# Issuing the maxima's transfer from ScalarE's queue in a fused attention kernel

**Trace summary.** The page is one execution under the profiler, slowest core; times in us unless marked ns, Lnnn a source line. Parts: engine busy times, 40 slices in busy tenths (PEclk is TensorE's granted clock), DMA queues, the critical chain, the costliest instruction groups (busy, mean ns, idle before and its releaser), DMA issues.

```text
span 470.5 us, 9857 instructions
## 1 busy us (share of the span) xinstructions
PE 387.9 (82%) x3361; PEld 204.9 (44%) x3361; DVE 330.7 (70%) x560; ACT 245.7 (52%) x469; POOL 222.7 (47%) x387
## 2 busy tenths in 40 slices
PE   5807996999699969998696989996999969999712
PEld 5503452545254534455252545453445425453312
DVE  7835772667488757977394769876697739778374
ACT  1320363775376745657273667664576626568410
POOL 9100132633358543763376336763375424556642
PEclk9965597999799988999797999999799979999955
DMA  8276362227321560427132452247042611001000
GB/s 242 59 172 171 90 154 51 71 68 164 86 69 47 134 140 14 123 70 175 30 95 64 122 134 66 72 112 158 2 114 69 163 40 38 13 3 45 3 24 23
DMA packets 31517, 41.09 MB, mean 87 GB/s; under 512 B 4080, under 2 KB 28016, under 8 KB 29168
## 3 DMA queue, kind: packets, MB, share of 16 engines
q1 hardware_dynamic: 31472, 40.48, 35.0%
HBM read 25.40 MB, written 14.68 MB: 85 GB/s over the span
## 4 chain that ended last, share of the span: by engine, by line
PE 61%; DMA 14%; DVE 11%; POOL 5%; issue 5%; ACT 2%; SPq 1%; POOLq 0%; DVEq 0%; ACTq 0%
PE o_ps L599 17%; PE sk_ps L573 14%; PE sq_ps L548 14%; DMA q_stack<-maxT 12%; PE sq_ps L552 5%; DVE neg_max L853 4%; PE misc L492 3%; DMA q_stack<-q_rows 2%; PE misc L515 2%; DVE k_stack L784 1%; PE misc L524 1%; PE misc L504 1%; PE misc L495 1%; POOL r_odd L1210 1%; PE misc L500 1%
## 5 line engine op out<-in xcount | busy, mean ns | idle before, releaser
L853 DVE TENSOR_REDUCE neg_max<-sq_ps 128x2 f32<-128x1024 f32 (+2 forms) x192 | 195.8, 1040 | 95.4 <-PE sq_ps L552 95.4
L749 ACT ACTIVATE probs<-sk_ps 128x512 f32<-128x512 f32 x320 | 185.5, 596 | 130.3 <-PE sk_ps L573 128.3
L573 PE MATMUL sk_ps<-q_stack,k_stack 128*128 128x512 bf16 (+3 forms) x512 | 122.7, 313 | 33.9 <-DMA q_stack<-maxT 29.1
L548 PE MATMUL sq_ps<-k_stack,q_stack 72*128 72x512 bf16 (+3 forms) x512 | 123.2, 321 | 20.6 <-DMA q_stack<-q_rows 13.8
L599 PE MATMUL o_ps<-probs,v_aug 128*32 128x256 f32 (+1 forms) x1536 | 107.9, 370 | 0.4 <-POOL probs L1138 0.4
L1138 POOL TENSOR_SCALAR_AFFINE_SELECT probs<-probs 128x512 f32<-128x512 f32 x64 | 41.2, 643 | 118.1 <-ACT probs L749 118.1
L552 PE MATMUL sq_ps<-neg_mask,ident_bf 128*128 128x128 bf16 (+2 forms) x352 | 90.5, 257 | 0.0
L548 PEld LDWEIGHTS sq_ps<-k_stack,q_stack 72*128 72x128 bf16 x512 | 48.2, 102 | 86.9 <-issue 43.7
L573 PEld LDWEIGHTS sk_ps<-q_stack,k_stack 128*128 128x128 bf16 x512 | 44.7, 100 | 76.3 <-issue 39.5
L599 PEld LDWEIGHTS o_ps<-probs,v_aug 128*32 128x32 f32 x1536 | 33.0, 110 | 41.9 <-issue 33.7
L1098 POOL TENSOR_SCALAR max_parts<-neg_max 128x16 bf16<-128x16 f32 x32 | 6.5, 204 | 75.4 <-DVE neg_max L853 74.7
(11 more groups left out here) (150 smaller groups left out, 423.0 us busy)
## 6 DMA issues: line engine op xcount, KB each, us to landing
k_stack<-k_rows SPq DMA_DIRECT2D x16, 576.0 KB
q_stack<-q_rows SPq DMA_DIRECT2D x48, 192.0 KB
k_rows<-c_parts SPq DMA_DIRECT2D x24, 192.0 KB, 3.2
k_rows<-e_parts SPq DMA_DIRECT2D x24, 192.0 KB, 3.2
xT<-in_xT_dram SPq DMA_DIRECT2D x8, 256.0 KB, 2.8
x_res<-in_x_dram SPq DMA_DIRECT2D x8, 256.0 KB, 3.0
out_dram<-out_sb SPq DMA_DIRECT2D x7, 256.0 KB, 3.7
probs<-in_downT_dram SPq DMA_DIRECT2D x3, 512.0 KB, 5.3
```

The lines of the kernel that those rows point to most:

```text
L548: pe.matmul(bank[:, i * width:(i + 1) * width], q[0:STACK, h, qb * P:(qb + 1) * P], k[0:STACK, h, 0:width], start=(i == 0), stop=False, sk ...
L573: mm = pe.matmul(ps_t[:, col:col + T - kb * P], k[:, h, kb * P:(kb + 1) * P], q[:, h, kb * P:T], start=True, stop=True, skip_group_check=True)
L749: nc.scalar.activation(probs[g % 2][:, s // 2, half:half + T], sk_ps[s % 2][:], ACT.Exp, scale=SCALE).then_inc(exp_ready, 1)
L853: nc.vector.tensor_reduce(dst, src, AX.X, ALU.max, negate=True).then_inc(sq_taken, 1)
```

**Timings so far.**

| | us |
|---|---|
| time before, median of 3 runs (474.17 to 477.15) | 476.75 |
| the profiled execution's own time | 472.26 |
| its span | 470.5 |
| TensorE busy, matmuls | 387.9 (82%) |
| VectorE busy | 330.7 (70%) |
| ScalarE busy | 245.7 (52%) |
| GpSimd busy | 222.7 (47%) |
| share of `q_stack<-maxT` in the chain that ended last | 12% |
| TensorE idle at the key scores until that transfer landed | 29.1 in 8 waits, longest 4.9 |

**Computes.**

```python
q_lat = (x @ Wq_down).reshape(b, t, H, L)        # k_lat, v_lat likewise; H, L = 16, 64
q_c = jnp.einsum('bthl,ld->bhtd', q_lat, Wq_up_c)
q_e = jnp.einsum('bthl,ld->bhtd', q_lat, Wq_up_e)
...
q = jnp.concatenate([q_c, _apply_rope(q_e, cos, sin)], axis=-1)
k = jnp.concatenate([k_c, _apply_rope(k_e, cos, sin)], axis=-1)
scores = jnp.einsum('bhqd,bhkd->bhqk', q, k) * scale
scores = jnp.where(causal[None, None], scores, -jnp.inf)
att = jax.nn.softmax(scores, axis=-1)
y = jnp.einsum('bhqk,bhkd->bhqd', att, v)
...
x = _layernorm(x + y @ Wc)
x = _layernorm(x + ffn(x))     # one 128x128 layer, its input and weight rounded to a 6-bit grid
```

**Patch.** ScalarE issues the transfer of the maxima, one slot after the slot in which it copied them. SyncE's two halves now wait, before each, for a count of the maxima's copies: the first for that of the group before, the second for that of this group.

```diff
                         if is_next(b + 1):
                             write_rotary(b + 1, 1 - par)
-                    if is_group(n + 1):
-                        m_par = (g + 1) % 2
-                        h0 = HG * ((g + 1) % GROUPS)
-                        dst = q_stack[par if g < 3 else 1 - par]
-                        sp.wait_ge(bank_taken["mT"], n + 2)
-                        settle(sp, settled)
-                        reached(sp, max_rows_placed, 16 * (n + 1))
-                        settle(sp, settled)
-                        sp.dma_start(dst[STACK:STACK + PARTS, h0:h0 + HG, :],
-                                     maxT[m_par][:, :]).then_inc(max_rows_placed, 16)
                     if g == 0 and is_next(b + 1):
                         for half in range(2):
+                            sp.wait_ge(bank_taken["mT"], n + 1 + half)
+                            settle(sp, settled)
                             place_half(b + 1, 1 - par, half)
...
                             nc.scalar.activation(maxT[(g + 1) % 2][:, :], mT_ps, ACT.Copy) \
                               .then_inc(bank_taken["mT"], 1)
+                        if (g, s - 2, "mT") in misc_uses() and is_group(n + 1):
+                            h0 = HG * ((g + 1) % GROUPS)
+                            dst = q_stack[par if g < 3 else 1 - par]
+                            act.wait_ge(bank_taken["mT"], n + 2)
+                            reached(act, max_rows_placed, 16 * (n + 1))
+                            act.dma_start(dst[STACK:STACK + PARTS, h0:h0 + HG, :],
+                                          maxT[(g + 1) % 2][:, :]).then_inc(max_rows_placed, 16)
```

**Predicted.** The prediction took the maxima's transfer, queued behind two halves on SyncE, to set TensorE's pace near the end of every second head group. Sum: 476.75 - 38 + 6 = 445 us, between 430 and 466.

**Outcome.** Change in run time: +2.6%.

The changed kernel takes 487.91 us (median of 4 runs, 483.77 to 492.9) against 475.46 us before (4 runs, 471.77 to 477.15). The ratio is 1.0256, with a 95% interval of 1.0191 to 1.0321. The profiled execution's span is 485.6 us at a granted clock of 0.891; before it was 470.5 us at the same clock. The profiled execution of the kernel before took 472.26 us, 3.2 us less than the median, so the spans lie further apart than the medians.

What follows compares the result with a forecast made beforehand.

Steps and rivals of the forecast that it cites:

- It should no longer wait for the large ones in front of it: Maxima's transfer, 7.90 us behind two halves in SyncE's queue, was to escape that wait by moving to another queue.
- The landing of 3.5 us that was forecast: Maxima issued by ScalarE at about 168.1 us were to land about 171.7, 0.7 us after TensorE ran dry.
- The halves themselves go out when they did: SyncE's issue of the next batch's stacks was to keep its time, the first half waiting for written rows, not maxima.
- 7.0 us for each batch, 49 us in all, of which 38 to be had: TensorE's wait for maxima: 4.6 us idle plus 2.4 at low clock, in seven batches; 43 us given back, taken as 38.
- A quarter of 26 us, 6 us, for ScalarE's issues: 32 issues of 0.81 us on half-busy ScalarE, whose exponentials free the key scores' banks; TensorE was to pay 6 us.
- The strongest other side, 490 us: Small packets wait behind the halves' in the DMA engines, nothing gained, half of 26 us paid; slower had chance 0.09.

**Why the prediction was wrong.**

The kernel became 12.4 us slower (475.46 to 487.91 us), where 445 us was forecast. The main cause, worth about half of that, is lost order: SyncE used to send the small transfer of the maxima issued in group 0 of a batch and then the two large halves of the next batch's stacks. In the changed kernel the first half waits only for the previous group's maxima, and in batch 4, which TensorE reaches late, the first half went out 1.7 us ahead of ScalarE's transfer and the second 0.2 us behind it. The maxima landed after 14.96 us, TensorE idled 11.1 us, and this batch took 10.9 of the 15.1 us by which the profiled span grew. Two runs bear it out. With the halves held back until the maxima had landed, the changed kernel took 481.3 us, 6.6 us less, and the batch was 1.4 us longer than before instead of 10.9. With the order reversed in one batch of the kernel before, and nothing on ScalarE's queue, the time rose by 9.1 us, to 484.2 us, through one wait of 15.7 us; the maxima landed 11.12 us after their issue instead of 2.72, but about 7 us of that wait came from SyncE issuing them later, which the changed kernel does not do.

**"It should no longer wait for the large ones in front of it."** That sentence of the prediction, on the small transfer in a queue of its own, is the step that failed, and with it went the whole gain. The prediction took the 7.9 us from issue to landing for a place in SyncE's queue. From ScalarE's empty queue, issued at the same instant, the transfer took 8.14 us in the same batch, and 7.3 to 9.2 us in the other ordinary ones. What was issued earlier went first here, from either queue. The landing of 3.5 us that was forecast came from no row: nothing in the profile before showed two queues at once, and its landing of 2.72 us (issue at 361.99 us) had neither half ahead of it. The Trainium skill, "DMA: Bandwidth & Descriptors", section "Issuing engines are not separate DMA queues", says that transfers of different issuing engines run on the same 16 DMA engines and interleave; the trace agrees in batch 4, where the maxima's packets move mixed with the second half's.

**What a second queue does give.** In batch 4 the maxima's rows, once the first began to move 6.4 us after its issue, passed singly among the second half's 8192-byte packets, 4 to 8 a microsecond, for 7.7 us. The Trainium skill, "DMA: Bandwidth & Descriptors", section "Queues, rings and completion order", has each DMA engine take turns between its queues packet by packet. The mixture of packets from 271.57 us on fits this; by the turns alone the rows should have begun at once, and the delay of 6.4 us before it is in the trace and not in that rule. What causes it stays open. The same page of the Trainium skill, section "Why a DMA increments its semaphore by 16 and not by 1", has a transfer spread over the largest number of engines up to 16 that divides the slowest dimension of both sides. The trace agrees in that each transfer of 48 rows into 3 partitions ends with 3 semaphore writes.

**"The halves themselves go out when they did."** This was wrong in the batch that counted, and the order of the halves and the maxima stood in the sum at nothing. It is true where the written rows come last, as at 160.00 us (before 159.65). In batch 4 the first half went out at 263.47 us (before 265.43), ahead of the maxima, and in batch 0 at 50.09 us (before 60.03). The prediction read only the batch at 160 us, and overlooked that the wait taken away from SyncE had also kept the halves behind the maxima when TensorE is late.

**7.0 us for each batch, 49 us in all, of which 38 to be had.** The prediction counted 4.6 us idle and 2.4 us at a low clock in each of seven batches. The size was right. (The wait comes once in a batch, at one group boundary in four, and not at every second one as the prediction says; its sum has the seven waits right.) With the first half held back until the maxima issued in group 0 had landed, the second until those issued in group 1 had, and ScalarE still the issuer, the wait vanished, the clock rose from 0.891 to 0.936, and the kernel took 439.3 us: 36.5 us below the kernel before (475.8 us beside that run), and 42.0 us below the changed kernel with both halves held back only until the maxima issued in group 0 had landed. The forecast netted 32 us. So the price of the wait was read rightly, and the means of removing it was wrong.

**A quarter of 26 us, 6 us, for ScalarE's issues.** Roughly the right size, by another way. An issue took 0.73 us. The same issues added to the kernel before, with an idle transfer of the same shape, made it 480.1 us for 475.1 (a ratio of 1.0092, between 1.0047 and 1.0136). TensorE hardly waits for ScalarE's exponentials there (1.4 us); the maxima landed later. With issues of 0.31 us, into DRAM, the ratio was 1.0105 (1.0018 to 1.0191, 4 runs). So it is not shown that issue time was paid, and that the term came out about right owes something to luck. With the order restored, 5.5 us stayed as well. So about half of the 12.4 us is the lost order (6.6), and most of the rest probably goes with the second stream of small transfers; how that one acts was not settled.

**The strongest other side, 490 us.** It named the right mechanism for the missing gain, that the small transfer's packets wait behind the halves' whatever the queue, and came within 2 us. But it reached that by paying half of 26 us for ScalarE's issues, and neither it nor the forecast had the lost order in it, so that it came so close is luck. The slower outcome deserved far more than a chance of 0.09, since no row spoke for a landing in 3.5 us.

**What to carry to other kernels.**

A small transfer that others wait for should be issued ahead of the large ones, or these held back. Another issuing engine did not let it overtake what had been issued before, and the queue that it shared with the large transfers had also guarded their order, which the move took away. Before such a move, list which waits on the old engine kept a large transfer behind the small one, and look at the batch in which the engines are least in step. Delaying a large transfer that had a group to spare gave 36 us here (475.8 to 439.3 us), with ScalarE as the issuer of the maxima; with SyncE it was not tried.

**What the runs showed of the hardware that had not been expected.**

A 12 KB transfer from an idle queue took 8.14 us to land while large ones issued 4.0 to 7.6 us earlier on another queue were under way, and 14.96 us with one half of the stacks issued ahead and one right behind; with nothing large ahead a transfer's first row moved 1.4 us after the issue. Two halves issued one right after the other (288 packets of 8192 bytes) took between 12.7 and 15.8 us, from the first packet's start to the last one's, from one batch and execution to another. That spread is as large as many of the differences between the waits above. An issue from ScalarE took 0.73 us where the destination had 3 partitions, and 0.31 us for the same 48 rows written to 48 rows in DRAM.
